# Moving TensorE's score heads and value sets for the VectorE exponentials to other steps of an attention schedule

### What is the reference?

```python
k = jnp.concatenate([extra_k, k], axis=2)      # 6404 + 1024 keys, 16 heads of 8
v = jnp.concatenate([extra_v, v], axis=2)
attn = jnp.einsum('bhnd,bhmd->bhnm', q * scale, k).astype(jnp.float32)
attn = jax.nn.softmax(attn, axis=-1).astype(dtype)
out = jnp.einsum('bhnm,bhmd->bhnd', attn, v)
...
return out @ w_proj.T + b_proj
```

### What was edited?

DVE's third group of each unit from the second on is scored one step later (offsets 3 and 5 in place of 2 and 4); those of unit 0 all go one step later too (8i + 1). A value set of DVE's groups that fell on an even offset (38, 54, 70, 86, 102 in most units) goes to the next odd one, where no value set of ACT's stands. Nothing is computed otherwise.

```diff
 LAG, FIRST_LAG, POLY_LAG, NEXT_LAG, SECOND, SUMS_AT, COPY_AT = 3, 4, 19, 11, 2, 8, 2
-POLY_STEPS = (-14, -6, 2, 19, 27, 35, 43, 51, 59, 67, 75, 83)
-POLY_STEP = [8 * i if u == 0 else LUT_FIRST[u] + POLY_STEPS[i] for u in UNITS_ALL for i in range(POLY_N[u])]
+POLY_STEPS = (-14, -6, 3, 19, 27, 35, 43, 51, 59, 67, 75, 83)
+POLY_STEP = [8 * i + 1 if u == 0 else LUT_FIRST[u] + POLY_STEPS[i] for u in UNITS_ALL for i in range(POLY_N[u])]
 FIRST_HEAD_AT = {step: d for d, step in enumerate(POLY_STEP)}
 SECOND_HEAD_AT = {step + SECOND: d for d, step in enumerate(POLY_STEP)}
-POLY_VALUES_AT = {max(POLY_STEP[d] + POLY_LAG, POLY_STEP[min(d + 1, POLY_ALL - 1)] + NEXT_LAG): d // 2 for d in range(1, POLY_ALL, 2)}
+
+
+def between_values(u, step):
+    return step + 1 - (step - LUT_FIRST[u]) % 2
+
+
+POLY_VALUES_AT = {between_values(UNIT_OF_POLY[d], max(POLY_STEP[d] + POLY_LAG, POLY_STEP[min(d + 1, POLY_ALL - 1)] + NEXT_LAG)): d // 2
+                  for d in range(1, POLY_ALL, 2)}
```

### What does the profiler show before the change?

One profiled execution on the slowest core, in us unless ns is written; L12 is line 12 of the kernel. 1 busy time (PEld: TensorE's weight loads), 2 busy tenths in 40 slices (PEclk: granted clock), 3 DMA queues, 4 the chain that ended last, 5 costly groups with the idle time before them and its releaser, 6 DMA issues.

```text
span 966.4 us, 16231 instructions
## 1 busy us (share of the span) xinstructions
PE 865.3 (90%) x6195; PEld 217.3 (22%) x6195; DVE 774.1 (80%) x960; ACT 831.7 (86%) x965; POOL 83.2 (9%) x116
## 2 busy tenths in 40 slices
PE   2515999999999999999999999999999999997667
PEld 2303111111111111111111111111111111115466
DVE  4544997689658999899989998999899989963435
ACT  1742999999999999999999999999999999990134
POOL 4646000000000000000000000000000000000235
PEclk9756999999999999999999999999999999997679
DMA  6873620000005400000054000000000000004330
GB/s 198 263 231 59 156 78 1 1 2 1 2 11 61 52 1 2 1 1 2 6 64 53 1 2 1 2 1 1 2 1 2 1 1 2 1 1 124 104 105 17
DMA packets 35509, 38.91 MB, mean 40 GB/s; under 512 B 2838, under 2 KB 32057, under 8 KB 34656
## 3 DMA queue, kind: packets, MB, share of 16 engines
q1 hardware_dynamic: 34560, 36.21, 15.8%
q0 software_dynamic: 864, 1.59, 0.5%
HBM read 27.47 MB, written 10.77 MB: 40 GB/s over the span
## 4 chain that ended last, share of the span: by engine, by line
PE 69%; ACT 14%; issue 6%; DMA 4%; DVE 4%; POOL 2%; SPq 1%; ACTq 0%; POOLq 0%; DVEq 0%
PE O L659 36%; PE S L618 23%; ACT work L891 13%; PE O L618 4%; PE S L857 2%; DMA kst<-k_parts 2%; DMA k_parts<-scratch 2%; PE S L866 1%; PE O L701 1%; DVE scratch L987 1%; PE O L729 1%; POOL slot_rows L596 1%; POOL scratch L550 1%; DVE work L1137 1%; DVE rest L1114 0%
## 5 line engine op out<-in xcount | busy, mean ns | idle before, releaser
L891 ACT ACTIVATE work<-S 128x1024 f32<-128x1024 f32 x844 | 776.1, 1110 | 26.7 <-PE S L618 25.5
L659 PE MATMUL O<-work,vres 128*9 128x512 f32 x3436 | 459.1, 597 | 0.0
L618 PE MATMUL S<-qst,kst 51*128 51x512 bf16 x1672 | 308.3, 387 | 18.4 <-DMA qst<-bound_rows 2.4
L618 PEld LDWEIGHTS S<-qst,kst 51*128 51x128 bf16 x1672 | 74.3, 93 | 485.9 <-ACT work L891 481.8
L1019 DVE TENSOR_SCALAR scratch<-O 128x512 int32<-128x512 f32 x138 | 95.2, 690 | 66.8 <-PE O L618 63.4
L1041 DVE SCALAR_TENSOR_TENSOR scratch<-scratch 128x1024 f32<-128x1024 f32 x92 | 112.1, 1219 | 0.0
L1051 DVE SCALAR_TENSOR_TENSOR scratch<-scratch 128x1024 f32<-128x1024 f32 x92 | 111.8, 1216 | 0.0
L1046 DVE SCALAR_TENSOR_TENSOR scratch<-scratch 128x1024 f32<-128x1024 f32 x92 | 111.8, 1215 | 0.0
L1057 DVE SCALAR_TENSOR_TENSOR scratch<-scratch 128x1024 f32<-128x1024 f32 x69 | 84.1, 1218 | 0.0
L659 PEld LDWEIGHTS O<-work,vres 128*9 128x9 f32 x3436 | 53.8, 88 | 120.0 <-issue 91.9
L618 PE MATMUL O<-qst,kst 51*128 51x512 bf16 x184 | 69.9, 380 | 0.0
(11 more groups left out here) (156 smaller groups left out, 440.2 us busy)
## 6 DMA issues: line engine op xcount, KB each, us to landing
kst<-k_parts SPq DMA_DIRECT2D x36, 236.0 KB
work<-in_ctx_dram SPq DMA_DIRECT2D x10, 640.0 KB, 6.7
k_parts<-scratch SPq DMA_DIRECT2D x14, 384.0 KB, 5.2
kst<-in_L_ffn_w_dram SPq DMA_DIRECT2D x16, 256.0 KB, 4.6
slot_rows<-blank SPq DMA_DIRECT2D x15, 129.0 KB, 6.5
vres<-slot_rows SPq DMA_DIRECT2D x5, 387.0 KB, 6.5
kst<-k_parts SPq DMA_DIRECT2D x12, 140.0 KB
qst<-q_parts SPq DMA_DIRECT2D x12, 128.0 KB
```

The source lines that it names most:

```text
L618: return nc.tensor.matmul(S[:, bank, :] if bank < S_SLOTS * TAKE else O[:, 1, :], kst[r, 2 * (g % 2) + j // 2, t * P:(t + 1) * P], qst[r, ...
L659: return nc.tensor.matmul(O[32 * j:32 * j + D + 1, 0, :], v, p, start=start, stop=stop, tile_position=(0, 32 * j))
L891: nc.scalar.activation(probs[:, p0:p0 + count, :], S[:, s0:s0 + count, :], ACT.Exp).then_inc(exp_done, 1)
```

### What were the times without the change?

| what | value |
|---|---|
| time, median of 3 runs | 963.98 us (963.04 to 964.98) |
| the profiled execution: its own time | 968.26 us |
| the profiled execution: its span | 966.4 us |
| PE busy | 865.3 us (90%) |
| ACT busy | 831.7 us (86%) |
| DVE busy | 774.1 us (80%) |
| ACT L891, the exponentials | 844 of 1110 ns mean, 776.1 us busy, 26.7 us idle before |
| ACT busy, 440 to 540 us | 99.49 of 100 us |
| PE busy, 440 to 540 us | 98.26 of 100 us |
| DVE busy, 440 to 540 us | 93.01 of 100 us |

### What happened to the run time?

Change in run time: +0.36%.

The changed kernel takes 969.79 us (median of 20 runs, 966.38 to 973.18). The kernel before, run beside it, takes 966.15 us (20 runs, 963.04 to 970.29; the 963.98 us above is the median of its first three). The ratio is 1.0036, 95% interval 1.0023 to 1.005: slower by 0.36%, and clear of noise; the medians differ by 3.6 us. The granted TensorE clock is the same in both profiles, 1.00 between 440 and 540 us, the higher of its two levels.

What follows compares the result with a forecast made beforehand. ScalarE was taken to bound the attention, with no slack. Seven boundaries at 0.97 us give 6.8 us, so 963.98 + 6.8 = 970.8 us, between 968.0 and 972.8; slower by over 0.2% with 0.91.

Steps and rivals of the forecast that it cites:

- ScalarE bounds the attention and has no slack to win a delay back: Attention: ScalarE runs 99 exponentials in 91.07 us without a gap, so the whole 0.97 us boundary delay reaches it and stays.
- The head goes behind the scores of offset 3, the copy behind the head, the value set behind the copy: Unit boundary: head at about 485.27, take 485.67 to 486.36, copy's end 487.07, new unit's first value set about 487.20.
- 0.97 us a boundary: Each of seven unit boundaries: first value set, and so the exponential of offset 9, 0.97 us later; 6.8 us in all.
- Within a unit no wait of ScalarE is there to be taken away: Inside a unit: value sets at odd steps even out TensorE's work, but ScalarE has no wait there to remove.
- all that smoothing can win is 2.7 us: Seven unit boundaries: smoothing can win at most ScalarE's two idle times there, 0.17 and 0.21 us, 7 x 0.38 = 2.7 us.
- The strongest way to the other side, the copy's delay hides: Boundary: TensorE gets through sooner, copy's delay hides, both stalls go, 961.3 us; faster by over 0.2% was given 0.04.

### Why was the prediction right in kind and too large?

Offset n is the n-th step after a unit's first; `vlast` is the last value set of the old unit, which TensorE does at offset 2. A value set is the group of matmuls that adds probabilities times values into the accumulator; a head is one 512 column piece of scores for DVE, and its take is DVE's first read of it; a value set is doubled where one of DVE's follows one of ACT's in the same step. Main cause: the first score head of a unit's third VectorE group, moved from offset 2 to offset 3, stands behind `vlast` instead of ahead of it. That delays DVE's copy of the old unit's sums, and TensorE's first value set of the new unit waits for that copy: it starts 4.80 us after the scores of offset 0, not 3.99 us. Moved alone with its second head, it made the kernel slower by 0.56% (0.36% to 0.77%), and the exponentials took 5.62 us longer in the trace. With only the first head put back in the changed kernel the exponentials took 4.75 us less, and the time was level with the kernel before (ratio 0.999, 0.9976 to 1.0004).

- **"ScalarE bounds the attention and has no slack to win a delay back": right.** Wherever TensorE is on time, exponentials end 0.917 us apart, in every kernel, and a delay at a boundary stays to the end: seven times 0.80 us of boundary loss came out as 5.62 us with the heads moved alone.
- **"The head goes behind the scores of offset 3, the copy behind the head, the value set behind the copy": right in its order, and close in its times.** Counted from the scores of offset 0, the head was expected at 3.03 us and ran at 3.04, the take at 3.43 and was at 3.45, the copy's end at 4.83 and was at 4.74, the value set at 4.96 and was at 4.80. The trace puts down idle time ahead of TensorE's matmuls to the take (7 times, 2.5 us) and to the copy (7 times, 1.5 us), and to neither in the kernel before. The Trainium skill, page "PSUM — Partial Sum Buffer", section "Engine vs sequencer instructions", has ScalarE's and VectorE's queues as strictly first in, first out, and matmuls as starting in program order; the trace agrees, as TensorE stood 0.35 us before a head that waited for DVE's take, and only then came to the unit's first value set.
- **"0.97 us a boundary": the value set alone came 0.81 us later, the exponential of offset 9 0.93 us.** DVE's take and copy overlap by 0.08 us, and the value set started 0.06 us after the copy, not 0.13. The value set moved from offset 102 to 103 added 0.11 us: with the value sets moved alone the boundary stretch grew from 12.53 to 12.64 us. The prediction had that move as free or helpful. Its stall goes (0.98 to 0.92 us between the ends of the exponentials of offsets 102 and 103), but TensorE is then late for the scores of offset 0, whose exponential follows one of half the width: 1.14 became 1.31 us.
- **"Within a unit no wait of ScalarE is there to be taken away", and "all that smoothing can win is 2.7 us": wrong, and the term that failed.** The sum put the gain inside the units at zero because the row of 99 exponentials shows no idle time. Small losses stand in it all the same: behind each doubled value set (offsets 38, 54, 70 and 86, and 102 at the boundary) 0.98 us between the ends of two exponentials in place of 0.917, behind the set at offset 13 1.04 us, and at four places of unit 0 1.10 us. In the changed kernel all of these are 0.92 us. Moving the sets to odd steps took 0.24 us off a unit between offsets 20 and 101, moving one from 13 to 15 took 0.14 us (the kernels that left it at 13 didn't get it), and unit 0 got 0.71 us from its heads one step later and the value sets that moved with them: 7 x 0.38 + 0.71 = 3.4 us won. So the net is 7 x 0.93 - 3.4 = 3.1 us, where the forecast was 6.8 us.
- **The time, 970.8 us, against 969.79 us measured: nearer than its reasoning, and that by luck.** The three runs it started from had a median of 963.98 us; twenty runs gave 966.15 us. The difference was forecast at 6.8 us and measured at 3.6 us. From 963.98 us that difference leads to 967.6 us, under the forecast's range of 968.0 to 972.8 us.
- **"The strongest way to the other side, the copy's delay hides": it didn't.** TensorE reached the copy's wait seven times out of seven.

Not settled: whether unit 0's 0.7 us comes from its heads or from the value sets that moved with them. Nor was it tried to have DVE copy the sums before it takes the head, which would show how much of the delay the order of these two makes. The value sets' gain as such is seen in the trace (1.04 us) and lies inside the noise of the time (1.0004, 0.999 to 1.0019).

### What carries over to other kernels?

Before work is moved on a bound engine's feeder, ask of each piece what is released behind it: here a 0.2 us score matmul, moved by one step, carried a copy and with it the accumulator's release, seven times 0.8 us. Measure the losses of a saturated engine by the distances between the ends of its instructions, or over a whole stretch, and not by its idle column: overlapping instructions hid losses of 0.06 to 0.18 us here, with no idle time shown. The distances between starts overstate them, 0.26 to 0.36 us for a loss of 0.06 us. And count a delay in what stands ahead in the in-order queue (`vlast`, about 1 us, for the first step; a pair of scores, 0.2 us, for the second) less what was waited for anyway, not in steps of the schedule.

### What did the runs show of the hardware?

Undisturbed ACTIVATEs of 1024 columns end every 0.917 us, though one behind a stall lasts 1.02 us: they overlap by 0.10 us. The Trainium skill, page "ScalarE: Activation LUTs", section "What ACT_TABLE_LOAD costs", gives 186 ns + 0.833 ns a column for an ACTIVATE with immediate scale and bias and an overlap of about 93 ns, from which an estimate is 1.04 us for one and 0.95 us from one to the next. The first agrees with the trace, the overlap nearly; for the second the measured 0.917 us decides. I had not expected the record of an ACTIVATE to grow while its successors keep their pace: starts stand 0.903 us apart and ends 0.917 us, and why the starts run ahead no run here shows. The mean length is 1110 ns before and 1142 ns after, with busy time falling from 776.1 to 774.0 us, so neither busy time nor mean duration tells what was lost.
